# Feed-forward parameter loads in order of use, a barrier beside the last store, three gathers left out, and a reordered end of the mean stage

## What was changed

1. In node_ffn the layer norm's ln_g and ln_b, W1, and then b1, alpha and b2 are loaded in this order. VectorE takes the first window pair through its statistics before it waits for ln_g and ln_b; it waits for b1, alpha and b2 only behind that pair, and ScalarE with it. ScalarE runs a square root on a constant first.
2. GpSimd's wait for the 25 stores of x1 moves from the end of node_ffn to the start of its own part of edge_mean.
3. The last group of gathers of the attention stage has 2 slots in place of 4, and that of the mean stage 3 tiles in place of 4; nothing reads the rows left out.
4. The last lap of the mean stage stands outside the loop, with the product and the normalization of the last but one window behind the sums of its last group. ScalarE takes the mean of the last window before the root of the last but one. Each rest store is issued ahead of the other rows of the window before, and the two sets of registers count their rests apart; only the last window keeps rest and others in sequence.

```diff
 # edge_attention, GpSimd (and VectorE's wait for the same rows)
+        def slots_in_group(n):
+            return GS - SLOTS + TILES + WINS - 1 if isinstance(n, int) and n == SLOT_GROUPS - 1 else GS
-                    for j in range(GS):
+                    for j in range(slots_in_group(n)):
                         pool.indirect_dma_start(out=kv[:, place(par, g), j, 0:2 * F], ...
...
 # edge_mean
+        def held_in_group(r, g):
+            return GS - TILES_PAD + TILES + 1 if isinstance(r, int) and r == ROUNDS and g == GS - 1 else GS
+        def is_last(at):
+            return isinstance(at, int) and at == LAPS - 1
         def mean_laps(eng, lap):
             for at in range(BEHIND + 1):
                 lap(at, at >= BEHIND, False)
-            with eng.Fori(BEHIND + 1, LAPS) as at:
+            with eng.Fori(BEHIND + 1, LAPS - 1) as at:
                 lap(at, True, True)
+            lap(LAPS - 1, True, True)
...
             def unit(r, u, first):
                 count_landed(r, u)
-                if first > STORE_AFTER:
-                    store(r * RING_UNITS + u - STORE_AFTER - 1, (u - STORE_AFTER - 1) % 2)
                 if first >= STORE_AFTER:
                     store_rest(r * RING_UNITS + u - STORE_AFTER, (u - STORE_AFTER) % 2)
+                if first > STORE_AFTER:
+                    store(r * (RING_UNITS // 2) + (u - STORE_AFTER - 1) // 2, (u - STORE_AFTER - 1) % 2)
...
-            for k in range(UNITS - STORE_AFTER, WINS):
-                store(k - 1, (k - 1) % 2)
+            for k in range(UNITS - STORE_AFTER, WINS - 1):
                 store_rest(k, k % 2)
-            store(WINS - 1, (WINS - 1) % 2)
+                store((k - 1) // 2, (k - 1) % 2)
+            store((WINS - 2) // 2, (WINS - 2) % 2)
+            store_rest(WINS - 1, (WINS - 1) % 2)
+            store((WINS - 1) // 2, (WINS - 1) % 2)
...
+            pool.wait_ge(e.x1_out, 16 * PAIRS)
             for u in range(RING_UNITS):
                 gather_unit(0, u)
...
 # edge_mean, ScalarE behind its laps
-            root(WINS - 2)
             take_mean(WINS - 1)
             copy_turned(WINS - 1)
+            root(WINS - 2)
             root(WINS - 1)
...
 # edge_mean, lap of VectorE (TensorE's: product likewise behind sum_group 3)
-                if out:
+                if out and not is_last(at):
                     take_y(at - BEHIND)
                 add_sums(at * RING + 3, 3)
+                if is_last(at):
+                    take_y(at - BEHIND)
...
 # node_ffn, SyncE
             load_x(0, 0, 2)
-            sp.dma_start(rows[:, 0, :], e.ln_g.to_broadcast([P, F])).then_inc(par_in, 16)
-            sp.dma_start(rows[:, 1, :], e.ln_b.to_broadcast([P, F])).then_inc(par_in, 16)
-            sp.dma_start(rows[:, 2, :], e.b2.to_broadcast([P, F])).then_inc(par_in, 16)
+            sp.dma_start(rows[:, 0, :], e.ln_g.to_broadcast([P, F])).then_inc(ln_in, 16)
+            sp.dma_start(rows[:, 1, :], e.ln_b.to_broadcast([P, F])).then_inc(ln_in, 16)
+            sp.dma_start(w1_sb[:], e.w1.rearrange("(c p) n -> p c n", p=P)).then_inc(w1_in, 16)
             for k, col in enumerate((e.b1, e.alpha)):
                 sp.dma_start(cols[:, k, :], col).then_inc(par_in, 16)
-            sp.dma_start(w1_sb[:], e.w1.rearrange("(c p) n -> p c n", p=P)).then_inc(w1_in, 16)
+            sp.dma_start(rows[:, 2, :], e.b2.to_broadcast([P, F])).then_inc(par_in, 16)
...
 # node_ffn, GpSimd
+            pool.wait_ge(par_in, 16 * 3)
             keep(0, 0, 2)
             keep(1, 1, 2)
             pair_laps(pool, body)
-            pool.wait_ge(x1_out, 16 * PAIRS)
...
 # node_ffn, VectorE, in period behind the statistics
+                if isinstance(n, int) and n == -2:
+                    dve.wait_ge(ln_in, 32)
...
-            dve.wait_ge(par_in, 16 * 5)
+            period(-2, 0, 0, 2, 0)
+            dve.wait_ge(par_in, 16 * 3)
             dve.tensor_scalar(neg[:], cols[:], -1.0, None, ALU.mult).then_inc(neg_made, 1)
...
             dve.wait_ge(neg_made, 3)
-            period(-2, 0, 0, 2, 0)
             period(-1, 0, 2, 2, 1)
...
 # node_ffn, ScalarE
-            act.wait_ge(neg_made, 1)
+            act.activation(mv3[:, 0, 2:3], e.eps_col[:], ACT.Sqrt)
             period(-2, 0, 0, 2, 0)
+            act.wait_ge(neg_made, 1)
             period(-1, 0, 2, 2, 1)
```

More of the change, by code:

```diff
@@ L70 @@
 assert NW >= F + P and (TILES + WINS - 1) * (LAPS - BEHIND) <= WINS * LAP * (LAPS - 1) and LAPS - BEHIND == WINS - 1
-assert TILES_PAD % UNIT == 0 and UNITS % RING_UNITS == 1 and HELD > WINS + GS and HELD & (HELD - 1) == 0
+assert TILES < TILES_PAD and SLOTS - GS < TILES + WINS - 1 and TILES_PAD % UNIT == 0 and UNITS % RING_UNITS == 1 and HELD > WINS + GS and HELD & (HELD - 1) == 0
 assert NW >= AW and BANKS == 4
@@ L175, in build @@
         e.out_par_in = e.sem("out_par_in")
+        e.x1_out = e.sem("x1_out")
         node_ffn(nc, e)
@@ L1298, in multiply_half @@
                 if half == 0:
-                    dve.wait_ge(rows_in[place(par, g)], 16 * GS * (place_turn(i, par, g) + 1))
+                    dve.wait_ge(rows_in[place(par, g)],
+                                16 * GS * place_turn(i, par, g) + 16 * slots_in_group(group_no(i, par, g)))
                 dve.wait_ge(q_picked, 2 * group_no(i, par, g) + half + 1)
@@ L1643, in edge_mean @@
         res_made = e.sem("res_made")
-        rest_out = e.sem("rest_out")
+        rest_out = [e.sem("rest_out0"), e.sem("rest_out1")]
         res_out = e.sem("res_out")
@@ L1685, in count_landed @@
                 for g in range(u * GS, (u + 1) * GS):
-                    sp.wait_ge(rows_in[g], 16 * GS * (r + 1))
+                    sp.wait_ge(rows_in[g], 16 * GS * r + 16 * held_in_group(r, g))
                     sp.sem_inc(landed, 1)
@@ L1694, in store_rest, with store @@
                 rest = sp.snap(out_regs[b][1], min_val=0, max_val=(WINS - 1) * P)
-                sp.dma_start(e.out[bass.ds(rest, P - LAST_WIN), :], region(win)[LAST_WIN:P, :]).then_inc(rest_out, 16)
-            def store(k, b):
-                sp.wait_ge(rest_out, 16 * (k + 1))
+                sp.dma_start(e.out[bass.ds(rest, P - LAST_WIN), :], region(win)[LAST_WIN:P, :]).then_inc(rest_out[b], 16)
+            def store(turn, b):
+                sp.wait_ge(rest_out[b], 16 * (turn + 1))
                 win = sp.snap(out_regs[b][0], min_val=0, max_val=WINS - 1)
@@ L1741, in gather_unit @@
                     pool.sem_inc(e.turns, 1)
-                    for j in range(GS):
+                    for j in range(held_in_group(r, g)):
                         at = (u * GS + g) * GS + j
@@ L1913, in lap @@
                 sum_group(at * RING + 2, 2)
-                if out:
+                if out and not is_last(at):
                     product(at - BEHIND)
                 sum_group(at * RING + 3, 3)
+                if is_last(at):
+                    product(at - BEHIND)
             pe.wait_ge(e.table_in, 48)
@@ L1967, in node_ffn @@
         ps_f = e.ps("ps_f", [P, 2, 512], F32, ctx)
+        ln_in = e.sem("ln_in")
         par_in = e.sem("par_in")
@@ L1982, in node_ffn @@
         x1_made = e.sem("x1_made")
-        x1_out = e.sem("x1_out")
         neg_made = e.sem("neg_made")
@@ L2049, in body @@
                 pool.wait_ge(x1_made, n + 1)
-                pool.dma_start(x1_v[:, bass.ds(2 * n, nw), :], x1_s[:, bass.ds(2 * n, nw), :]).then_inc(x1_out, 16)
+                pool.dma_start(x1_v[:, bass.ds(2 * n, nw), :], x1_s[:, bass.ds(2 * n, nw), :]).then_inc(e.x1_out, 16)
+            pool.wait_ge(par_in, 16 * 3)
             keep(0, 0, 2)
```

## The computation

```
# x: 6250 x 256 f32; src, dst: 100000 edges, dst sorted
# layer 0: graph attention (8 heads of 32) and a feed-forward
q, k, v = x @ Wq, x @ Wk, x @ Wv
e = einsum('ehd,ehd->eh', k[src], q[dst]) / 16
a = softmax of e over the edges of each dst
rst = layernorm(segment_sum(v[src] * a, dst) + x, ln_g, ln_b)
h = rst @ W1 + b1                              # 256 -> 1024
h = where(h > 0, h, prelu_alpha * h)
rst = layernorm(rst + h @ W2 + b2, ln_g, ln_b)
x = layernorm(x + rst)
# layer 1: mean over the edges, then a linear layer
agg = segment_sum(x[src], dst) / max(count, 1)
out = layernorm(x + relu(agg @ W.T + b))
```

## Where the time went without the edit

| what | value |
|---|---|
| time, median of 3 runs | 2606.82 us (2606.33 to 2607.91) |
| profiled execution, time / span of its core | 2607.99 us / 2606.4 us |
| TensorE busy, matmul | 2089.3 us, 80% of the span |
| VectorE, ScalarE, GpSimd busy | 1766.9, 1407.9, 1601.7 us |
| gathers of the mean stage (L1744) | 784, 951 ns each |
| gathers of the attention stage (L1157) | 832, 949 ns each |
| loads of the feed-forward's start, us from issue to landing | ln_g 3.1, ln_b 4.6, b2 5.9, b1 5.9, alpha 6.5, W1 and W2 (1 MB each) 9.8 at the median |
| granted TensorE clock, 1211-1229, 1586-1597 and 2577-2607 us | 0.62, 0.56, 0.61 |

### One profiled run, no edit

How to read it: one execution, slowest core, us unless ns; L and a number is a source line. 1 busy time by engine, 2 the same in 40 slices (tenths; PEclk the granted TensorE clock), 3 DMA queues, 4 the chain that set the end, 5 groups by cost and what they waited for, 6 DMA issues and landing times. The chain is left out here.

```text
span 2606.4 us, 53040 instructions
## 1 busy us (share of the span) xinstructions
PE 2089.3 (80%) x10262; PEld 1506.0 (58%) x10263; DVE 1766.9 (68%) x3834; ACT 1407.9 (54%) x3612; POOL 1601.7 (61%) x1695
## 2 busy tenths in 40 slices
PE   8989999989989998996999995666665666666565
PEld 3566666656656666664888884444444444444443
DVE  5388888878888887885899996344444444444443
ACT  3566666666666666664555453444444444444443
POOL 2157777777777777771111114777777777777774
PEclk9999999999999999998999997788788778878887
DMA  7757887877777777772111112334333433333332
GB/s 205 238 169 239 246 239 238 245 239 240 239 239 235 247 240 229 238 239 81 33 36 36 36 44 65 106 108 113 111 110 110 113 111 111 110 113 111 111 111 84
DMA packets 168539, 401.96 MB, mean 154 GB/s; under 512 B 38860, under 2 KB 73915, under 8 KB 168351
## 3 DMA queue, kind: packets, MB, share of 16 engines
q0 software_dynamic: 106496, 328.31, 42.8%
q1 hardware_dynamic: 61855, 71.39, 8.9%
HBM read 370.86 MB, written 28.72 MB: 153 GB/s over the span
## 5 line engine op out<-in xcount | busy, mean ns | idle before, releaser
L1157 POOL DMA_INDIRECT kv<-kv_rows,stage x832 | 789.5, 949 | 333.7 <-issue 254.1
L1744 POOL DMA_INDIRECT r_buf<-x_rows,r_stage x784 | 745.9, 951 | 243.4 <-issue 221.8
L1888 PE MATMUL ps_mean<-r_buf,nodes 128*128 x1664 | 561.1, 497 | 385.1 <-SPq L1687 309.4
L1888 PEld LDWEIGHTS ps_mean<-r_buf,nodes 128*128 128x128 f32 x1664 | 390.2, 245 | 538.0 <-issue 472.1
L1825 DVE TENSOR_TENSOR nodes<-nodes,ps_mean 128x256 f32 x832 | 350.5, 421 | 492.0 <-PE ps_mean L1888 390.6
L1521 PE MATMUL ps_sum<-kv,hot_m 128*128 128x265 f32 x1664 | 525.9, 410 | 43.4 <-DVE ps_sum L1395 33.6
L1215 ACT ACTIVATE nodes<-ps_sum x832 | 327.5, 394 | 327.9 <-PE ps_sum L1521 220.9
L1767 ACT ACTIVATE nodes<-iota_f,neg_loc 128x128 f32<-128x128 f32 x832 | 264.8, 389 | 315.8 <-PE ps_mean L1888 309.5
L1505 PE MATMUL ps_q<-nodes,hot_t 128*128 x2496 | 370.3, 280 | 32.9 <-issue 25.2
L1505 PEld LDWEIGHTS ps_q<-nodes,hot_t 128*128 128x128 bf16 x2496 | 239.5, 96 | 192.9 <-issue 106.0
L1302 DVE TENSOR_TENSOR kv<-kv,ps_q 128x512 f32<-128x512 f32 x416 | 273.9, 679 | 105.3 <-PE ps_q L1505 102.5
(11 more groups left out here) (265 smaller groups left out, 2295.4 us busy)
## 6 DMA issues: line engine op xcount, KB each, us to landing
loc_all<-loc_rows SPq DMA_DIRECT2D x52, 512.0 KB, 5.7
kv<-kv_rows,stage POOLq DMA_INDIRECT x832
r_buf<-x_rows,r_stage POOLq DMA_INDIRECT x784, 2.7
kv_rows<-nodes SPq DMA_DIRECT2D x9, 1280.0 KB, 5.8
nodes<-in_xT SPq DMA_DIRECT2D x20, 320.0 KB, 7.3
x_all<-in_x SPq DMA_DIRECT2D x24, 256.0 KB, 2.7
x_rows<-x_all POOLq DMA_DIRECT2D x24, 256.0 KB, 2.6
out<-nodes SPq DMA_DIRECT2D x49, 96.0 KB
```

The source lines that it names most:

```text
L1157: pool.indirect_dma_start(out=kv[:, place(par, g), j, 0:2 * F], out_offset=None, in_=e.kv_rows[:, :], in_offset=bass.IndirectOffsetOnAxis( ...
L1744: pool.indirect_dma_start(out=r_buf[:, at * F:(at + 1) * F], out_offset=None, in_=e.x1_rows[:, :], in_offset=bass.IndirectOffsetOnAxis(ap= ...
L1888: pe.matmul(ps_sum[:, g % 2, j, :], hot[:, g % 2, j, :], r_buf[:, bass.ds(at * F, F)], start=True, stop=True).then_inc(summed, 1)
```

## Forecast, written ahead of the run

The prediction took waits at three stage boundaries to set the time, each saving shifting all that follows: 6.5 (feed-forward start) + 1.8 (barrier) + 4.7 (end) = 13 us, gathers 0, so 2594 us; 2590 to 2598 for 8 in 10.

## Measured

Run time went down by 0.54%.

The time falls from 2605.78 us (median of 6 runs, 2602.18 to 2607.91) to 2591.44 us (6 runs, 2587.64 to 2593.86): ratio 0.9946, 95% interval 0.9936 to 0.9956, 14.3 us. The forecast was 2594 us.

What follows compares the result with a forecast made beforehand.

Steps and rivals of the forecast that it cites:

- three larger terms: Savings forecast at the feed-forward start (6.5 us), the barrier (1.8 us) and the end (4.7 us).
- The start of the feed-forward: First window pair needs only x, ln_g and ln_b, so the first product starts earlier; 6.5 us saved.
- 8 us won at the first product: Feed-forward start: b1, alpha, b2 landing behind W1 hold back PReLU and second pair, so 6.5 of 8 us remain.
- The open condition: Feed-forward start: product can start near 1220.5 if W1, no longer queued behind b1, alpha and b2, has landed.
- The end: After the last window: unblocked stores 2.4 us, last sums ahead of normalization 2.6, less 0.3 for new sequence; 4.7 us.
- The barrier: Between last store (1590.9) and first gather (1596.28): the store's landing overlaps the barrier; 1.8 us saved.
- Its landing now overlaps the barrier: Barrier: the last store's landing, taken as 2.6 us, runs during the barrier; 1.8 us counted.
- The gathers left out: Attention and mean stages: leaving out the last gathers saves 0 us, since VectorE's work follows later anyway.
- the mean stage's last sums wait for VectorE as much as for rows: Mean stage's end: reason given why leaving out a gather there saves 0 us.
- The rival: Feed-forward: 5% less clock over its 360 us in the shifted phase, +18 us, 2612 us; slower given 0.03.

## Review

### Why the prediction was right, part by part

The change made the kernel 14.3 us faster (ratio 0.9946, 0.9936 to 0.9956), because each stage boundary it touches lay on the path to the end, and what was saved there was not lost later. The trace gives 7.0 us at the start of the feed-forward, 5.0 us behind the last gather, 1.2 us at the barrier and 1.2 us for one gather. The forecast was 13 us: 6.5, 4.7, 1.8 and 0. The mechanism of the three larger terms was right; that the sum came within 1.4 us is partly luck, since the barrier was put 0.6 us too high and the gathers 1.2 us too low. The forecast of 2594 us also started from 2607 us, where the median of the kernel before came out at 2605.78 us.

**The start of the feed-forward, forecast 6.5 us: right, and the largest part.** With this part alone the kernel took 2601.16 against 2607.78 us (ratio 0.9974, 0.9965 to 0.9983), and the stretch from the first x load to the last store of the feed-forward fell from 379.7 to 373.1 us. VectorE had waited 16.81 us for five loads when its first work needed none of the five, and then 0.74 us more for a square root behind ScalarE's table load of 1.28 us. The Trainium skill, "ScalarE: Activation LUTs", section "What ACT_TABLE_LOAD costs", gives about 1283 ns for the load; the trace agrees with 1.28 us, and shows the next activation right behind it. The forecast held that of 8 us won at the first product 1.5 would be lost again, because b1, alpha and b2, now behind the 1 MB of W1, would hold back the PReLU and the second pair. That step failed, and so did the 8 us, in opposite directions. The three landed 10.6 us behind the first load (8.9 before), but the first PReLU waited 2.29 us for the product itself and TensorE took up the second pair without a wait: 7.3 us were won at the first product, and 7.0 of them were kept at the end of the stage. The forecast put the product 9.3 us behind the first load; it came at 10.4, since ln_b landed 5.6 us after its issue and not 4.6. The open condition, that W1 has landed by then, was met only thanks to the new order: with the loads in the old order and everything else of this part the product waited 1.81 us for W1 and the stretch was 375.1 us. So the split waits and the early square root together give 4.6 us; what each gives was not run.

**The end, forecast 4.7 us as 2.4 for the stores and 2.6 for the last sums, less 0.3: right.** With the end alone the time was 2602.23 us (ratio 0.9979), and the time from the last gather to the end fell from 26.6 to 21.6 us. The new order of stores alone gave 24.3 us, so 2.3 us are the stores' and 2.7 us the last lap's, give or take 0.6 us, by which the last window's own time moved between kernels. In the kernel before it was SyncE's chain, one window in 3.5 us from the landing of the last gather on, that set the end: 26.6 us in that kernel and in all four variants with the old stores, whether the last window was ready 18.4 or 19.6 us behind the last gather. With the new order SyncE no longer waits 1.0 us per window for the rest to land and takes 2.54 us. The last lap's order without it was not run; as long as that chain sets the end, it should show nothing.

**The barrier, forecast 1.8 us: mis-sized, 1.2 us.** "Its landing now overlaps the barrier" is what happens, but the size was off: the forecast took 2.6 us for the landing, which is what a store of two windows takes. The last store has one window and landed in 2.0 us, and 0.57 us of that are GpSimd's own issue, so there were only 1.4 us to hide. With the wait moved alone the first gather came 4.2 us behind the last store's issue (5.4 before). In the kernel after GpSimd idles 3.61 us between the two and the store has landed 2.2 us ahead of the gather, so the barrier and what runs right behind it are the longer arm. That the 1.2 us reach the end is not shown by that run, whose gathers took 1.0 us longer; in the kernel after the gathers' stretch was no longer than with only the gathers left out (982.3 and 982.1 us), so there it did.

**The gathers left out, forecast 0: wrong by 1.2 us.** For the two of the attention stage it was right as far as the traces can tell: with only the gathers left out that stage took 1095.1 us, against 1092.7 to 1097.4 us in kernels that have them. The step that failed is that "the mean stage's last sums wait for VectorE as much as for rows". It considered only the sums. SyncE counted the last landing before it began its last stores, so one gather fewer (1.25 us of pace) started that chain earlier: the gathers' stretch fell from 983.5 to 982.1 us (983.3 to 984.5 in the six kernels with all gathers) while the end behind it stayed at 26.6 us. It stays worth 1.2 us in the kernel after (982.3 us), where the last window comes 15.8 us behind the last gather, nearly as with the end alone and all gathers (15.6).

**The rival, 5% less clock over the feed-forward in its shifted phase (+18 us), did not come.** Of the 7.3 us won at the first product 7.0 were left at the last store, 25 pairs later. The granted clock from the first x load to the last store was 0.97 before and 0.98 after.

Three things stay open. The profile of after is 4.5 us shorter in the attention stage than that of before; the gathers do not explain it, and it is read here as spread between executions, though the kernels in which that stage is unchanged took 1092.7 to 1097.4 us and none as little as its 1091.3. The parts measured alone add up to 16.1 us (6.6, 5.6, 2.4, 1.5) against 14.3 together; the intervals, about 2.4 us to either side for each, are too wide to tell whether the parts overlap. By the stretches they add up to 14.2 us (6.6, 5.0, 1.4, 1.2) against 14.4 in the kernel after. And what the barrier's remaining 3.61 us consist of, no run takes apart.

### What to carry to other kernels

At a stage's start, give each consumer a wait for what it reads first, and then look at the queue order: splitting the waits, with a table load moved ahead, gave 4.6 us and the order of the loads up to 2.0 more, because a 1 MB weight stood behind small slow loads. At a kernel's end, follow the storing engine as a chain of its own; a time from last input to end that stays the same to 0.1 us (26.6 here) while the compute moves by 1.2 us is its sign. The savings at the stage boundaries of this kernel added up, 14.2 us part by part and 14.4 together; they can be read from stretches of the trace better than from times, since runs here spread by 4 to 8 us. But a stretch has a spread too, 1.2 us here where nothing was changed, and a part of that size needs a second stretch or a named wait to carry it.

### What the hardware showed beyond that

- Storing an output window costs SyncE far more than its issues: in the kernel before one window took 3.5 us of SyncE's time, of which 0.35 and 0.84 us are the issues themselves, 1.0 us was the wait for the rest to land, and the register load (TENSOR_LOAD) ahead of each rest store took 638 ns at the median of 49. The Trainium skill, "DMA: Bandwidth & Descriptors", section "Latency and other measured facts", gives a floor of about 600 ns for it; the median agrees with it, while the shortest of the 49 took 492 ns, below that figure.
- The loads that read one row for all 128 partitions landed late for their size: in the kernel after ln_g and ln_b (128 KB each) took 4.4 and 5.6 us from issue to landing, the 256 KB of x ahead of them 2.6 us. Between the x rows and W1, while ln_g and ln_b were landing and W1 had been issued behind them in the same queue, the rate fell to 27 to 110 GB/s; then it rose to 369 to 423 GB/s with W1. That the replication is the reason is not shown: no run loads the rows another way.
- Issues on SyncE grew longer behind the load of W1: that of alpha took 1.09 us in the kernel after and 0.43 us in the kernel before, where it stood ahead of W1, and b2 0.76 against 0.43 us, without a wait named by the profile. With the feed-forward part alone they took 1.01 and 1.04 us.
